# A layer norm of a layer norm taken from the first one's variance, ahead of differential attention, in a fused perceiver kernel on one Trainium2 core

## The chip, the cores and the metric

The kernel runs on one core of a Trainium2 chip. Its time is the device time of one launch in microseconds (us), the median of several runs. Everything is float32.

## The reference, cut to what matters

Six residual layers act on x, 128 sequences of 32 tokens with 256 columns; the context has 257 tokens of 256 columns for each sequence. The change lies at the entry of the fifth layer. There the layer's input is normalized twice: once by the outer residual step, and once more inside the layer, ahead of the differential attention.

```
def _layernorm(x, axis=-1, eps=1e-05):
    m = jnp.mean(x, axis=axis, keepdims=True)
    v = jnp.var(x, axis=axis, keepdims=True)
    return (x - m) / jnp.sqrt(v + eps)

def _L1_attn_ref(x, Wq, Wk, Wv, lq1, lq2, lk1, lk2, Wo, bo, ln1_g, ln1_b, ...):
    skip = x
    h = _layernorm(x, ln1_g, ln1_b)
    src2 = _diff_attn(h, Wq, Wk, Wv, lq1, lq2, lk1, lk2, Wo, bo)
    conn = skip + src2
    ...

x = x + _L1_attn_ref(_layernorm(x, axis=-1), ...)
```

The outer norm gives z = (x - m) / sqrt(v + eps). The inner norm, called h1 in the kernel, takes mean and variance of z again and is followed by a gain and a bias per column (ln1_g, ln1_b). z itself is needed too: it is the inner residual (skip).

## The kernel before, in words

The 4096 tokens are worked in eight groups of 512: four tiles of 128 tokens on the partitions (t = 0 to 3). For each group there is a `front` (cross attention, distance attention, the router, and a mixture of experts whose weights are loaded from memory), a `back` (two plain attentions and a feed-forward part, the differential attention, its feed-forward part, and the key memory), and a `side` (the feed-forward part of the differential attention's layer).

Each engine runs its own program, and each program is cut into slots by `yield`. The string `PERIOD` lists, for one period, in which order slots of the front (f), of the back (b) and of the side (s) are issued; all engines follow the same string. In a period the front of group k runs beside the back of group k - 1, so the last group's back runs alone. Within an engine the order is fixed: an instruction that waits holds everything behind it. Engines meet by counting semaphores; `V.step("h1", "var", p)` marks an instruction of VectorE (DVE), and `V["h1", "var", p]` is what another waits for. A, O and PE do the same for ScalarE (ACT), GpSimd (POOL) and TensorE (PE).

Norms of the back go in two parts, p = 0 (tiles 0 and 1) and p = 1 (tiles 2 and 3). For each part DVE takes `bn_stats` of each tile, `variance` (two `bn_aggr`, then variance plus eps into `veB`, line 1616), POOL takes the power -1/2 (`rstd`, line 565, into `rstdB`), and DVE scales the tiles with mean and root (`scaled_part`, line 1623).

Around the change the DVE does this for the back:

- `ffn("y2", ...)` (line 1969) adds the products of the feed-forward part to `xnB`, tile by tile, in five slots i = 0 to 4; under it the norm y3 runs. `more(p)` ends y3 with gain and residual sum, so that `xB` holds x, and takes z's statistics and variance.
- `first_of_layer(p)` scales z into `xnB`, takes statistics of `xnB` (line 1958) and their variance: this is h1's. `first_of_layer(0)` stands in slot i == 4, `more(1)` and the scaling of h1's first part into `hh` in the next slot, `first_of_layer(1)` in the one after, the scaling of h1's second part in the last.

PE turns `hh` (line 785, tile `sbuf`), ACT evicts it with gain and bias into `aTB` (line 1301), PE projects it with `wqkv` (line 790). ACT copies q and k (line 1485), SP writes them to memory and reads them back in another layout (lines 512 and 518, called the relay here), ACT spreads k into `k_diag` (line 1481, tile `work`), and PE forms the scores (line 1173).

Slots of the front that stand between these: the router's product and its evaluation on DVE (lines 1764 to 1776 in one slot, 1792 to 1836 in two more), the four gate and up products of the shared expert on PE (line 958), each read by ACT (line 1394) and by DVE (line 1782). POOL sends the 512 normalized rows to their experts' slots with eight indirect DMAs (line 607), once DVE has worked out the slots; in POOL's program they stand behind the slot of h1's second root. Behind them stand the adds `zb` (line 560), which add the output bias to `xnB`.

Of the kernel before, what the change touches and what calls it, by code (L numbers as in the profile page):

```python
# [24 lines left out]
ALU = mybir.AluOpType  # L25
# [5 lines left out]
T = 4  # L31
# [8 lines left out]
EPS = 1e-5  # L40
# [91 lines left out]
def build(nc, marks, dram):  # L132
    with ExitStack() as ctx:
        def sb(name, cols):
            return ctx.enter_context(nc.sbuf_tensor(name, [P, cols], F32))[:]
# [7 lines left out]
        def tiles(name, n=D):  # L143
            return sb(name, T * n).rearrange("p (t d) -> p t d", t=T)
# [14 lines left out]
        oTA = pair("oTA", D).rearrange("p s (k n) -> p s k n", k=KT)  # L159
        stA, mvA, veA, rstdA = tiles("stA", 6), tiles("mvA", 2), sb("veA", T), sb("rstdA", T)  # L160
        mrA, mrB = sb("mrA", T), sb("mrB", T)
        smA, riA, mxA = sb("smA", H), sb("riA", H), sb("mxA", H)
        pos, own = tiles("pos", 3), sb("own", 3)
        dist = tiles("dist", S)
# [15 lines left out]
        xnB = tiles("xnB")  # L180
# [6 lines left out]
        stB, mvB, veB, rstdB = tiles("stB", 6), tiles("mvB", 2), sb("veB", T), sb("rstdB", T)  # L187
        mx, sm, ri = pair("mx", 32), pair("sm", 32), pair("ri", 32)
        rs, nm, nm2 = sb("rs", T), sb("nm", T), sb("nm2", T)
# [29 lines left out]
        hh = sbuf[:, 0:T * D].rearrange("p (t d) -> p t d", t=T)  # L219
# [34 lines left out]
        pe_done, vec_done, act_done, pool_done = (sems[n] for n in names[:4])  # L254
# [15 lines left out]
        PE, V, A, O = (Steps(marks.setdefault("0" + e, {})) for e in "pvao")  # L270
# [73 lines left out]
        PARTS = dict.fromkeys(("y1", "y2", "n1", "n2"), (range(T - 1), range(T - 1, T)))  # L344
# [6 lines left out]
        def span(tag, p):  # L351
            tt = PARTS[tag][p]
            return slice(tt[0], tt[-1] + 1)
# [3 lines left out]
        def names_of(g):  # L357
            return [Of(c, g) for c in counts]
# [8 lines left out]
        def wait_scaled_of(V, A):  # L367

            def wait_scaled(e, tag, t):

                if t < HALF or tag in PARTS:
                    e.wait_ge(vec_done, V[tag, t])
                else:
                    e.wait_ge(act_done, A[tag, t])
            return wait_scaled

        with nc.Block() as block:
# [175 lines left out]
            def _(pool):  # L553
                def chains(g):
                    PE, V, A, O = names_of(g)
                    PE1, V1, A1, O1 = names_of(g - 1)
                    wait_scaled = wait_scaled_of(V, A)
                    xA = xB = xs3[g % 3]
                    def add(tag, t, out, a, b):
                        nc.gpsimd.tensor_tensor(out, a, b, ALU.add).then_inc(pool_done, O.step(tag, t))  # L560

                    def rstd(tag, p):
                        ve, out = (veA, rstdA) if tag in ("n1", "n2") else (veB, rstdB)
                        pool.wait_ge(vec_done, V[tag, "var", p])
                        nc.gpsimd.tensor_tensor(out[:, span(tag, p)], ve[:, span(tag, p)], mhalf[:, 0:len(PARTS[tag][p])],  # L565
                                                ALU.pow).then_inc(pool_done, O.step(tag, "rstd", p))

                    def norm(tag, ve, rstd, then=None):

                        pool.wait_ge(vec_done, V[tag, "var"])  # L570
                        nc.gpsimd.tensor_tensor(rstd, ve, mhalf[:, 0:T], ALU.pow).then_inc(pool_done, O.step(tag, "rstd"))
                        yield
                        if then:
                            then(0)
                        yield
                        if then:
                            then(1)
                        yield
# [44 lines left out]
                    def back():  # L623
# [33 lines left out]
                            yield  # L657
                        rstd("y3", 0)
                        yield
                        rstd("z", 0)  # L660
                        yield
                        rstd("y3", 1)
                        rstd("h1", 0)
                        yield
                        rstd("z", 1)
                        yield
                        rstd("h1", 1)
                        yield
                        for t in range(T):
                            wait_scaled(pool, "h1", t)  # L670
                            add("zb", t, xnB[:, t], xnB[:, t], w["bo2"])
                        for _ in range(1 + T + 1 + 9 + 2):
                            yield
# [17 lines left out]
                        for i in range(T + 2):  # L691
                            yield
                            yield
                            if i < T:
                                t = i
# [16 lines left out]
                            if 1 <= i <= T:  # L712
                                t = i - 1
# [18 lines left out]
                    def side():  # L732
# [15 lines left out]
                        yield  # L748

                    return front, back, side  # L750

                follow(chains)
# [806 lines left out]
            def _(v):  # L1559
                def chains(g):  # L1560
                    PE, V, A, O = names_of(g)
                    PE1, V1, A1, O1 = names_of(g - 1)
                    wait_scaled = wait_scaled_of(V, A)
                    xA = xB = xs3[g % 3]
                    vv = nc.vector

                    def own_steps():
                        v.wait_ge(vec_done, V.n)
# [41 lines left out]
                    def variance(tag, p):  # L1610
                        st, mv, ve = (stA, mvA, veA) if tag in ("n1", "n2") else (stB, mvB, veB)
                        for t in PARTS[tag][p]:
                            v.wait_ge(vec_done, V[tag, "st", t])
                            vv.bn_aggr(mv[:, t, :], st[:, t, :]).then_inc(vec_done, V.step())
                        own_steps()
                        vv.tensor_scalar(ve[:, span(tag, p)], mv[:, span(tag, p), 1], EPS, None, ALU.add).then_inc(  # L1616
                            vec_done, V.step(tag, "var", p))

                    def scaled_part(tag, p, src, dst):
                        mv, rs = (mvA, rstdA) if tag in ("n1", "n2") else (mvB, rstdB)  # L1620
                        v.wait_ge(pool_done, O[tag, "rstd", p])
                        for t in PARTS[tag][p]:
                            vv.tensor_scalar(dst[:, t, :], src[:, t, :], mv[:, t, 0:1], rs[:, t:t + 1], ALU.subtract,
                                             ALU.mult).then_inc(vec_done, V.step(tag, t))
# [248 lines left out]
                    def back():  # L1873
# [9 lines left out]
                        for i in range(T + 2):  # L1883
                            if i < T:
                                t = i
# [9 lines left out]
                            if i >= 2:  # L1895
                                t = i - 2
# [13 lines left out]
                        for i in range(T + 2):  # L1910
                            if 1 <= i <= T:
                                t = i - 1
# [4 lines left out]
                            if i < T:  # L1917
                                t = i
# [6 lines left out]
                            if i >= 2:  # L1925
                                t = i - 2
# [13 lines left out]
                        def more(p):  # L1940
                            scaled_part("y3", p, xnB, xnB)
                            for t in PARTS["y3"][p]:
                                v.wait_ge(vec_done, V["y3", t])
                                vv.tensor_tensor(xnB[:, t, :], xnB[:, t, :], w["g3"], ALU.mult).then_inc(vec_done, V.step("y3", "g", t))
                            for t in PARTS["y3"][p]:
                                v.wait_ge(pool_done, O["xbe3", t])
                                v.wait_ge(vec_done, V["y3", "g", t])
                                vv.tensor_tensor(xB[:, t, :], xB[:, t, :], xnB[:, t, :], ALU.add).then_inc(vec_done, V.step("x4", t))
                            for t in PARTS["z"][p]:
                                v.wait_ge(vec_done, V["x4", t])  # L1950
                                vv.bn_stats(stB[:, t, :], xB[:, t, :]).then_inc(vec_done, V.step("z", "st", t))
                            variance("z", p)

                        def first_of_layer(p):
                            scaled_part("z", p, xB, xnB)
                            for t in PARTS["h1"][p]:
                                v.wait_ge(vec_done, V["z", t])
                                vv.bn_stats(stB[:, t, :], xnB[:, t, :]).then_inc(vec_done, V.step("h1", "st", t))
                            variance("h1", p)

                        def ffn(tag, ready, dst, then):
                            for _ in range(FF // P):
# [14 lines left out]
                        def under_y2(i):  # L1977
                            if i == 2:
                                variance("y3", 0)
                            if i == 3:  # L1980
                                more(0)
                            if i == 4:
                                variance("y3", 1)
                                first_of_layer(0)
                        yield from ffn("y2", "y2b", xnB, under_y2)
                        more(1)
                        v.wait_ge(pe_done, PE["xpv", T - 1])
                        scaled_part("h1", 0, xnB, hh)
                        yield
                        first_of_layer(1)  # L1990
                        yield
                        scaled_part("h1", 1, xnB, hh)
                        yield

                        def less_maximum(i):
# [68 lines left out]
                        for i in range(T + 2):  # L2064
# [9 lines left out]
                            if i >= 2:  # L2074
                                t = i - 2
# [6 lines left out]
                        for i in range(T + 2):  # L2082
                            if i < T:
                                t = i
# [20 lines left out]
                            if 1 <= i <= T:  # L2105
                                t = i - 1
# [24 lines left out]
                            if 1 <= i <= T:  # L2131
                                t = i - 1
# [117 lines left out]
```

## Time and profile before

| | us |
|---|---|
| median of 3 runs | 3067.68 (3059.14 to 3075.49) |
| the profiled execution | 3069.27 |
| its span, first to last instruction | 3067.2 |
| PE busy | 2375.9 |
| DVE busy | 1821.0 |
| POOL busy | 904.1 |
| ACT busy | 890.3 |

The profile is one execution. Times in its rows are microseconds from the first instruction; a timeline merges neighbouring instructions of the same line, and gives in brackets how long the engine had been idle and what ended it. `x8` is the number of instructions in a row. The mean granted clock of PE is 0.889 of its full speed.

### The profile page before, as it was taken

What the parts mean: (1) busy time and instruction counts of PE and PEld (TensorE: products, weight loads), DVE (VectorE), ACT (ScalarE), POOL (GpSimd) and SP (SyncE); (2) the same over time, 40 slices, a digit from 0 to 9 for tenths busy, and PEclk for the clock granted to TensorE, in tenths of its full rate; (3) what the DMA queues carried; (4) which work ended last, traced back from release to release, by engine and by line L of the source; (5) the groups of instructions that cost most, each with busy time, mean ns of one, the idle gap of its engine ahead of it and who ended that gap; (6) DMA issues with size and microseconds to landing.
All of it is one profiled execution on the core that took longest, in us unless ns stands there. A gap on an engine that the chain in (4) does not pass through costs nothing. (4 is left out here: it accounts for less than half of the span.)

```text
span 3067.2 us, 47752 instructions
## 1 busy us (share of the span) xinstructions
PE 2375.9 (77%) x16712; PEld 1751.5 (57%) x16712; DVE 1821.0 (59%) x7158; ACT 890.3 (29%) x1949; POOL 904.1 (29%) x1124
## 2 busy tenths in 40 slices
PE   4795799768995789958997689957899488867544
PEld 2484468545774458735685457744587356743432
DVE  2413556765648548575667666485485756583557
ACT  1212342222422333223422334223332224222211
POOL 0102214322243224242143233342242322432152
PEclk8797999978997999969998799979999799986767
DMA  7274246330653326241463325433362414523100
GB/s 246 76 269 169 88 131 220 102 130 35 198 176 112 131 86 217 97 152 65 142 209 103 130 80 187 141 138 104 110 217 87 155 42 158 193 71 112 28 0 7
DMA packets 215213, 392.32 MB, mean 128 GB/s; under 512 B 83872, under 2 KB 168096, under 8 KB 189760
## 3 DMA queue, kind: packets, MB, share of 16 engines
q1 hardware_dynamic: 208832, 372.49, 35.9%
q0 software_dynamic: 6144, 16.79, 1.6%
q8 instruction: 134, 2.20, 0.3%
q14 instruction: 103, 0.84, 0.1%
HBM read 350.55 MB, written 38.67 MB: 127 GB/s over the span
## 5 line engine op out<-in xcount | busy, mean ns | idle before, releaser
L995 PE MATMUL ps<-xbT,stream 128*128 128x128 f32 x2560 | 314.2, 276 | 8.5 <-DMA stream<-in_experts 7.9
L995 PEld LDWEIGHTS ps<-xbT,stream 128*128 128x128 f32 x2560 | 303.2, 192 | 22.2 <-DMA stream<-in_experts 13.6
L565 POOL TENSOR_TENSOR rstdB<-veB,mhalf 128x2 f32<-128x2 f32 (+1 forms) x112 | 82.0, 732 | 626.2 <-DVE veB L1616 626.2
L335 POOL TENSOR_TENSOR hTB<-pb,sbuf 128x2048 f32<-128x2048 f32 x32 | 152.5, 4777 | 379.6 <-DVE pb L2029 379.6
L565 POOL TENSOR_TENSOR rstdA<-veA,mhalf 128x3 f32<-128x3 f32 (+1 forms) x32 | 23.2, 726 | 505.6 <-DVE veA L1616 505.6
L1008 PE MATMUL ps<-stream,hTA 128*128 128x256 f32 x640 | 152.5, 381 | 12.0 <-issue 7.6
L1220 PE MATMUL ps<-ident,work 128*50 128x128 f32 x32 | 12.0, 376 | 192.2 <-POOL work L728 127.5
L995 PE MATMUL ps<-xbT,ctxA 128*128 128x128 f32 x1280 | 157.7, 276 | 3.7 <-DMA ctxA<-in_experts 3.6
L995 PEld LDWEIGHTS ps<-xbT,ctxA 128*128 128x128 f32 x1280 | 151.4, 192 | 13.3 <-DMA ctxA<-in_experts 7.4
L1419 ACT COPY yb<-ps 128x256 f32<-128x256 f32 x120 | 44.3, 369 | 380.1 <-PE ps L1008 380.1
L1244 PE MATMUL ps<-aTB,w1a 128*128 128x256 f32 x512 | 126.6, 391 | 19.3 <-ACT work L1541 17.6
L1852 DVE TENSOR_TENSOR hTA<-ps,hTA 128x512 f32<-128x512 f32 x120 | 81.7, 686 | 98.0 <-PE ps L995 97.6
L1008 PEld LDWEIGHTS ps<-stream,hTA 128*128 128x128 f32 x640 | 115.4, 190 | 28.5 <-issue 16.1
L790 PE MATMUL ps<-cmat,aTB 128*128 128x512 f32 x256 | 121.0, 617 | 5.6 <-DVE sbuf L2102 5.6
L1244 PEld LDWEIGHTS ps<-aTB,w1a 128*128 128x128 f32 x512 | 96.7, 194 | 47.0 <-ACT work L1541 25.9
L1220 PEld LDWEIGHTS ps<-ident,work 128*50 128x50 f32 x32 | 3.7, 115 | 208.9 <-POOL work L728 206.9
L958 PE MATMUL ps<-aTA,stream 128*128 128x512 f32 x256 | 118.9, 609 | 4.8 <-DVE hTA L1782 4.8
L683 POOL TENSOR_TENSOR mx<-mx,mhalf 128x16 f32<-128x16 f32 x32 | 93.0, 2907 | 99.6 <-DVE mx L2049 99.5
L1123 PE MATMUL ps<-aTB,w1x 128*128 128x512 f32 x256 | 120.1, 605 | 0.9 <-ACT aTB L1301 0.9
L1253 PE MATMUL ps<-w2a,work 128*128 128x256 f32 x512 | 114.0, 381 | 7.4 <-ACT work L1541 7.4
L1411 ACT ACTIVATE hTA<-ps 128x512 f32<-128x512 f32 x120 | 71.7, 597 | 148.8 <-PE ps L995 147.7
L1133 PE MATMUL ps<-w2x,hTB 128*128 128x256 f32 x512 | 113.1, 379 | 0.8 <-ACT hTB L1466 0.8
(300 smaller groups left out, 5597.0 us busy)
## 6 DMA issues: line engine op xcount, KB each, us to landing
stream<-in_experts SPq DMA_DIRECT2D x88, 1024.0 KB, 5.2
stream<-in_experts SPq DMA_DIRECT2D x88, 512.0 KB, 6.0
ctxA<-in_experts SPq DMA_DIRECT2D x40, 1024.0 KB, 5.5
work<-in_ctxT SPq DMA_DIRECT2D x32, 1028.0 KB, 5.7
hTB<-in_ctxN SPq DMA_DIRECT2D x32, 1024.0 KB, 8.3
down<-in_experts SPq DMA_DIRECT2D x40, 512.0 KB, 6.6
ctxA<-in_ctxT SPq DMA_DIRECT2D x16, 1024.0 KB, 5.4
stream<-in_ctxT SPq DMA_DIRECT2D x16, 1024.0 KB, 8.7
```

The costliest lines, as they stand in the source:

```text
L335: return e.tensor_tensor(out.rearrange("p (a d h) -> p a d h", a=8, d=16), a.unsqueeze(2).broadcast_to([P, 8, 16, 16]), vals[:, t, :].rear ...
L565: nc.gpsimd.tensor_tensor(out[:, span(tag, p)], ve[:, span(tag, p)], mhalf[:, 0:len(PARTS[tag][p])], ALU.pow).then_inc(pool_done, O.step(t ...
L683: nc.gpsimd.tensor_tensor(mx[:, (i - 1) % 2, 0:16], mx[:, (i - 1) % 2, 16:32], mhalf[:, 0:16], ALU.pow).then_inc(pool_done, O.step("rms", ...
L790: ins = mm(out, aT[:, k, t * P:(t + 1) * P], wt[:, k, cols], start=k == 0, stop=k == KT - 1)
L958: ins = mm(ps[:, 2 * (f % 2) + u, :], up_down(w_up[0])[:, u, k, f * P:(f + 1) * P], aTA[:, k, :], start=k == 0, stop=k == KT - 1)
L995: ins = mm(ps[:, 2 * (b % 2) + u, f * P:(f + 1) * P], wu[:, u, k, f * P:(f + 1) * P], xbT[:, b % 2, k, :], start=k == 0, stop=k == KT - 1)
L1008: ins = mm(ps[:, 4, 0:D], hb[:, b % 2, f * P:(f + 1) * P], wd[:, f, :], start=f == 0, stop=f == HID // P - 1)
L1123: ins = mm(ps[:, 5 + f % 2, :], kt(w1)[:, k, f * P:(f + 1) * P], aTB[:, k, :], start=k == 0, stop=k == KT - 1)
L1133: ins = mm(ps[:, (7, 5)[t % 2], 0:D], hF[:, f, t * P:(t + 1) * P], w2v[:, f, :], start=f == 0, stop=f == FF // P - 1)
L1244: ins = mm(ps[:, bank, f % 2 * 2 * P:(f % 2 + 1) * 2 * P], kt("w1a")[:, k, f * P:(f + 1) * P], aTB[:, k, cols], start=k == 0, stop=k == KT ...
L1253: ins = mm(ps[:, bank, t % 2 * D:(t % 2 + 1) * D], hF2[:, f, t % 2 * P:(t % 2 + 1) * P], w2v[:, f, :], start=f == 0, stop=f == FF // P - 1)
L1852: vv.tensor_tensor(hb[:, b % 2, :], ps[:, 2 * (b % 2) + 1, :], hb[:, b % 2, :], ALU.mult).then_inc(vec_done, V.step("hid", b))
```

## The change

The mean of z is zero and its variance is v / (v + eps), so h1's norm of z is (x - m) times one root of v (1 + eps) + eps^2. The diff takes it so: `more(p)` forms that expression into a new buffer `veH` right after z's variance, POOL takes its root into `rstdH`, and `hh` is scaled from `xB` with z's mean. The statistics, the aggregation and the variance of `xnB` are gone. With this the places change. On POOL the h1 root of a part now stands ahead of z's root, one slot earlier than before. On DVE the first part of `hh` is scaled in slot i == 4 ahead of z, where the wait for `xpv` moves too, and the second part of `hh` is scaled one slot earlier than before, again ahead of z. The adds `zb` wait for z in place of h1.

```diff
--- before.py
+++ after.py
@@ -159,6 +159,7 @@
         oTA = pair("oTA", D).rearrange("p s (k n) -> p s k n", k=KT)
         stA, mvA, veA, rstdA = tiles("stA", 6), tiles("mvA", 2), sb("veA", T), sb("rstdA", T)
         mrA, mrB = sb("mrA", T), sb("mrB", T)
+        veH, rstdH = sb("veH", T), sb("rstdH", T)
         smA, riA, mxA = sb("smA", H), sb("riA", H), sb("mxA", H)
         pos, own = tiles("pos", 3), sb("own", 3)
         dist = tiles("dist", S)
@@ -560,7 +561,7 @@
                         nc.gpsimd.tensor_tensor(out, a, b, ALU.add).then_inc(pool_done, O.step(tag, t))
 
                     def rstd(tag, p):
-                        ve, out = (veA, rstdA) if tag in ("n1", "n2") else (veB, rstdB)
+                        ve, out = (veA, rstdA) if tag in ("n1", "n2") else (veH, rstdH) if tag == "h1" else (veB, rstdB)
                         pool.wait_ge(vec_done, V[tag, "var", p])
                         nc.gpsimd.tensor_tensor(out[:, span(tag, p)], ve[:, span(tag, p)], mhalf[:, 0:len(PARTS[tag][p])],
                                                 ALU.pow).then_inc(pool_done, O.step(tag, "rstd", p))
@@ -657,17 +658,17 @@
                             yield
                         rstd("y3", 0)
                         yield
+                        rstd("h1", 0)
                         rstd("z", 0)
                         yield
                         rstd("y3", 1)
-                        rstd("h1", 0)
-                        yield
+                        yield
+                        rstd("h1", 1)
                         rstd("z", 1)
                         yield
-                        rstd("h1", 1)
                         yield
                         for t in range(T):
-                            wait_scaled(pool, "h1", t)
+                            wait_scaled(pool, "z", t)
                             add("zb", t, xnB[:, t], xnB[:, t], w["bo2"])
                         for _ in range(1 + T + 1 + 9 + 2):
                             yield
@@ -1617,7 +1618,7 @@
                             vec_done, V.step(tag, "var", p))
 
                     def scaled_part(tag, p, src, dst):
-                        mv, rs = (mvA, rstdA) if tag in ("n1", "n2") else (mvB, rstdB)
+                        mv, rs = (mvA, rstdA) if tag in ("n1", "n2") else (mvB, rstdH if tag == "h1" else rstdB)
                         v.wait_ge(pool_done, O[tag, "rstd", p])
                         for t in PARTS[tag][p]:
                             vv.tensor_scalar(dst[:, t, :], src[:, t, :], mv[:, t, 0:1], rs[:, t:t + 1], ALU.subtract,
@@ -1950,13 +1951,8 @@
                                 v.wait_ge(vec_done, V["x4", t])
                                 vv.bn_stats(stB[:, t, :], xB[:, t, :]).then_inc(vec_done, V.step("z", "st", t))
                             variance("z", p)
-
-                        def first_of_layer(p):
-                            scaled_part("z", p, xB, xnB)
-                            for t in PARTS["h1"][p]:
-                                v.wait_ge(vec_done, V["z", t])
-                                vv.bn_stats(stB[:, t, :], xnB[:, t, :]).then_inc(vec_done, V.step("h1", "st", t))
-                            variance("h1", p)
+                            vv.tensor_scalar(veH[:, span("h1", p)], mvB[:, span("h1", p), 1], 1.0 + EPS, EPS * EPS, ALU.mult,
+                                             ALU.add).then_inc(vec_done, V.step("h1", "var", p))
 
                         def ffn(tag, ready, dst, then):
                             for _ in range(FF // P):
@@ -1981,15 +1977,15 @@
                                 more(0)
                             if i == 4:
                                 variance("y3", 1)
-                                first_of_layer(0)
+                                v.wait_ge(pe_done, PE["xpv", T - 1])
+                                scaled_part("h1", 0, xB, hh)
+                                scaled_part("z", 0, xB, xnB)
                         yield from ffn("y2", "y2b", xnB, under_y2)
                         more(1)
-                        v.wait_ge(pe_done, PE["xpv", T - 1])
-                        scaled_part("h1", 0, xnB, hh)
-                        yield
-                        first_of_layer(1)
-                        yield
-                        scaled_part("h1", 1, xnB, hh)
+                        yield
+                        scaled_part("h1", 1, xB, hh)
+                        scaled_part("z", 1, xB, xnB)
+                        yield
                         yield
 
                         def less_maximum(i):
```

## Rows read from the trace of the kernel before

**Rows 1.** The page's chain that ended last: shares of the span by engine.
```profile
PE 4%; DVE 3%; ACT 1%; issue 0%; POOL 0%; DMA 0%; POOLq 0%; DVEq 0%; ACTq 0%
```

**Rows 2.** Timeline of DVE, fourth group: start, us, line, op, out<-in, count, [idle <-releaser].
```profile
1464.36 0.73 DVE L1623 TENSOR_SCALAR xnB<-x,mvB,rstdB 128x256 f32<-128x256 f32 x2
1465.01 0.75 DVE L1958 BATCH_NORM_STATS2 stB<-xnB 128x6 f32<-128x256 f32 x2
...
1466.08 0.18 DVE L1764 COPY lg<-ps 128x32 f32<-128x32 f32 x1
...
1471.41 0.17 DVE L1616 TENSOR_SCALAR veB<-mvB 128x2 f32<-128x2 f32 x1
1471.50 0.74 DVE L1623 TENSOR_SCALAR sbuf<-xnB,mvB,rstdB 128x256 f32<-128x256 f32 x2
1472.34 0.19 DVE L1792 TENSOR_TENSOR comb<-msk,ex 128x32 f32<-128x32 f32 x1
...
1473.11 0.68 DVE L1782 TENSOR_TENSOR hTA<-ps,hTA 128x512 f32<-128x512 f32 x1
...
1477.59 0.73 DVE L1623 TENSOR_SCALAR xnB<-x,mvB,rstdB 128x256 f32<-128x256 f32 x2
...
1480.21 0.79 DVE L1623 TENSOR_SCALAR sbuf<-xnB,mvB,rstdB 128x256 f32<-128x256 f32 x2 [0.22 <-POOL rstdB L565]
```

**Rows 3.** Timeline of PE, two places ahead of the stretch and the stretch.
```profile
1207.79 1.13 PE L800 MATMUL ps<-wo,oTB 128*128 128x256 f32 x4 [1.09 <-ACT oTB L1334]
...
1410.92 0.44 PE L1093 MATMUL ps<-ident,pb 128*128 128x128 f32 x2 [1.54 <-DVE ri L1929]
...
1472.56 0.60 PE L785 MATMUL ps<-ident,sbuf 128*128 128x128 f32 x4
1473.85 3.70 PE L958 MATMUL ps<-aTA,stream 128*128 128x512 f32 x8 [0.69 <-DVE hTA L1782]
1480.74 1.12 PE L785 MATMUL ps<-ident,sbuf 128*128 128x128 f32 x4 [3.19 <-DVE sbuf L1623]
1483.02 8.82 PE L790 MATMUL ps<-wqkv,aTB 128*128 128x512 f32 x16 [1.17 <-ACT aTB L1301]
...
1506.90 1.07 PE L1173 MATMUL ps<-work,sbuf 32*32 32x128 f32 x32
```

**Rows 4.** Stretches: us, busy PE, PEld, DVE, ACT, POOL (x), PE's granted clock, DMA, GB/s.
```profile
1186.00:1210.00 24.00, 20.91 (x156) 19.27 (x156) 21.55 (x19) 5.44 (x14) 17.53 (x6) 1.00 0.81 284
1411.30:1418.10 6.80, 6.34 (x30) 3.48 (x28) 2.66 (x10) 0.89 (x3) 1.31 (x2) 0.50 0.42 157
1479.70:1486.40 6.70, 4.50 (x8) 2.19 (x9) 1.08 (x3) 1.50 (x4) 5.30 (x6) 0.50 1.00 405
```

**Rows 5.** Timeline of POOL, the same group.
```profile
1463.31 0.70 POOL L565 TENSOR_TENSOR rstdB<-veB,mhalf 128x2 f32<-128x2 f32 x1 [5.29 <-DVE veB L1616]
...
1480.36 1.08 POOL L607 DMA_INDIRECT x_slots<-hTA,slot  x1 [0.18 <-issue]
```

**Rows 6.** Timeline of ACT, the same group.
```profile
1481.46 1.50 ACT L1301 ACTIVATE aTB<-ps,lb,lg 128x128 f32<-128x128 f32 x4 [3.28 <-PE ps L785]
...
1499.59 4.90 ACT L1481 ACTIVATE work<-hTB,diag 128x256 f32<-128x256 f32 x12
```

**Rows 7.** Timeline of SP, the same group: one issue of the relay.
```profile
1494.55 0.47 SPq L518 DMA_DIRECT2D hTB<-qk_rows  x1
```

**Rows 8.** DMA issues of the stretch: out<-in, engine, count, KB, us to landing.
```profile
down<-in_experts SPq DMA_DIRECT2D x1, 512.0 KB, 10.1
...
hTB<-qk_rows SPq DMA_DIRECT2D x4, 128.0 KB, 2.7
```

**Rows 9.** Timeline of DVE, last group.
```profile
2853.95 0.17 DVE L1616 TENSOR_SCALAR veB<-mvB 128x2 f32<-128x2 f32 x1
...
2857.66 1.54 DVE L1623 TENSOR_SCALAR sbuf<-xnB,mvB,rstdB 128x256 f32<-128x256 f32 x2 [0.81 <-POOL rstdB L565]
```

**Rows 10.** Timeline of PE, last group.
```profile
2858.52 1.43 PE L785 MATMUL ps<-ident,sbuf 128*128 128x128 f32 x4 [2.91 <-DVE sbuf L1623]
```

## The prediction

> **What bounds the kernel now.** I read the chain of work that ended last first. It names no culprit: its largest shares are 4% on PE and 3% on DVE, spread over many lines [rows 1]. By the table above the span is 3067.2 us and its execution 3069.27, so 2.1 us lie around it; the median of the runs is 1.6 below that execution. The price of this change has to be read from its own stretch.
>
> So I read, engine by engine, the stretch of the fourth group of 512 tokens in which the h1 norm stands. DVE goes from 1464.36 to 1480.21 with hardly a pause: the back half's norms are interleaved with the front half's routing (lines 1764 to 1836) and its gate products (line 1782) [rows 2]. PE is short of work there. It waits 0.69 us for line 1782, then 3.19 us for the second half of `hh`, and 1.17 us more for ACT's eviction of it [rows 3]. All seven groups that have a front half beside them show this wait of 3.19 us; one row stands for them [rows 3]. **DVE, not the root on POOL, is late here**: DVE's own wait for the last root is 0.22 us [rows 2].
>
> Then comes the clock. Inside those waits PE's granted clock falls to the lower level, 1.2 GHz (0.50 in the stretch from 1479.7 to 1486.4, where 1.00 is 2.4 GHz) [rows 4]. The first sixteen projections of `wqkv` therefore take 8.82 us; eight of the same width took 3.70 before the fall [rows 3], so sixteen would take about 7.1, since each adds 0.43. Behind them PE works off its queue, and the scores start at 1506.90 with no wait in their row [rows 3]: they are late because PE is.
>
> **The change, part by part.** All positions are those of the fourth group.
>
> 1. Slot of i == 4, first half. Before, from 1464.36 to 1466.08, DVE does two z scalings, two bn_stats, two aggregations and one small op [rows 2]: 1.72 us. After, it does four scalings; two advance DVE by 1465.01 - 1464.36 = 0.65 [rows 2], so 1.30. The new `veH` op, one slot earlier, adds 0.08, the step from one such small op to the next independent instruction (1471.41 to 1471.50) [rows 2]. Gain 1.72 - 1.30 - 0.08 = 0.34.
>  Added wait: the h1 root stands ahead of the z root on POOL, and DVE, with the front's routing queued behind it, waits for both. The first z root now starts at 1463.31 and takes 0.70 [rows 5]; the h1 root starts 0.08 later, at 1463.39, and two at 0.70 end near 1464.9. The z scaling wants it at 1464.36 + 0.08 + 0.65 = 1465.09. Hidden, with 0.2 to spare; two roots at 0.8 would cost nothing, and at 0.95 about 0.2.
>
> 2. Next slot. The `hh` scaling of the first half (1471.50 to 1472.34) [rows 2] leaves it, and one `veH` op takes its place; the routing behind waits for that op's end. It starts at 1471.50 - 0.34 = 1471.16, takes 0.17 like the one before it [rows 2], and the front's work follows at about 1471.35 instead of 1472.34: 0.99 earlier, and with it the expert numbers and the slots.
>
> 3. PE's third shared tile waited for line 1782 until 1473.85 [rows 3]. That product ran from 1473.11 for 0.68 [rows 2]; 0.99 earlier it ends at 1472.80. PE's turn of the first half, 0.34 earlier, ends at 1472.56 + 0.60 - 0.34 = 1472.82 [rows 3]. So the tile runs from 1472.86 to 1476.56 instead of to 1477.55.
>
> 4. Slot after the routing. Before: z scaling at 1477.59, statistics, aggregation, a POOL root, line 1782, and only then `hh` at 1480.21 [rows 2]. After: `hh` comes first, at 1477.59 - 0.99 = 1476.60, its root long done. Its first tile is there 0.41 later, half a us after PE is free, so PE turns from 1477.06 instead of 1480.74 [rows 3]: **3.7 us earlier**. The 3.19 us wait shrinks to 0.5.
>
> 5. The clock. With 0.5 and about 1.36 us of waiting left, the fall may not come. From the turn's start the first tile's turn (half of 0.60) [rows 3], ACT's eviction of four pieces (1.50) [rows 6] and two handings over of about 0.1 lead to projections at 1479.06 instead of 1483.02: 4.0 earlier, and 1.36 after PE's turn ends. They take 7.1 instead of 8.82, 1.7 less: 5.7 in all. If the fall stays, 3.7. These are the two ends. Nearest rows: a wait of 1.09 at 1207.79 stood in a stretch at 1.00, while one of 1.54 ahead of 1410.92 was followed by 0.50 [rows 3, 4]. What is left here lies between. I take five groups at 5.7 and two at 3.7: 5.1 a group.
>
> 6. POOL's queue. The h1 root of the second half no longer stands ahead of the eight sends of rows to their slots, which began at 1480.36 behind it [rows 5]; they now follow the slots, over 4 us earlier. Their first reader on PE stands just ahead of the scores, which waited for nothing [rows 3], and the adds `zb` behind them come earlier as well. I cost this at nothing; what hides it is PE's queue, and were that gone, the sends would only be earlier.
>
> 7. What is late next: the relay of q and k through memory, from the `wqkv` tiles to `k_diag`. It starts up to 5.7 us earlier, into queues full of expert loads that start only 0.99 earlier. The third tile's k was issued at 1494.55 [rows 7] and takes 2.7 [rows 8], so it landed near 1497.3. ACT's last twelve spreads took 4.90 from 1499.59 [rows 6], and ended 2.4 before the scores. Were the relay not a moment earlier, the spreads would end at 1497.3 + 4.9 = 1502.2, and 4.7 of the gain would still stand; one us earlier, and 5.7 stands. So its bound lies inside the ends of step 5.
>
> 8. The last group has no front half. The `hh` scaling of the second half starts at 2857.66 after a wait of 0.81, and its two tiles take 1.54 beside POOL's adds, instead of the 0.73 at 1464.36 [rows 2, 9]. After: the slot before gains 0.34 as in step 1, the small op of 2853.95 [rows 9] comes at 2853.61, `veH` at 2853.69, the root after it from about 2853.95 to 2854.65, `hh` at 2854.7, and PE turns at 2855.15 instead of 2858.52 [rows 10]: 3.4.
>
> **The sum.** 7 x 5.1 + 3.4 = 39.1 us off 3069.27 is 3030.2, and 1.6 less for the median: **3029**. Everything behind the stretch waits on it, so I expect no later absorber.
>
> **The rivals.**
> (a) The clock falls as before in every group: 7 x 3.7 + 3.4 = 29.3, and 3038. For it: the wait ahead of 1410.92 [rows 3]. Against: the longest wait goes.
> (b) DVE and POOL get in each other's way, since the sends now start while DVE still scales. Two scalings beside POOL's adds took 1.54 instead of 0.73 [rows 9]; at that price 0.8 a group is lost, 7 x 4.3 + 3.4 = 33.5, and 3034. Against: the two `hh` scalings at 1480.21 ran beside the first send and took 0.79 [rows 2, 5].
>  The Trainium skill, page "SBUF — State Buffer", section "Who interferes with whom", says that VectorE and GpSimd share one pair of ports, which one instruction holds to its end while the other is blocked. It would make (b) the rule; the adds of the last group agree with it, the first send hardly does.
> (c) Only the removed work counts, because something else holds `hh` or the projections: then two bn_stats and what follows them go from each half. In the first half that is 1466.08 - 1465.01 = 1.07 [rows 2], in the second the same, less 0.08 for each small op: 2.0 a group, 16 over eight: 3052. Against: PE's waits name DVE.
> (d) Slower: the relay's DMAs queue behind the expert loads. Before, an expert's last load took 10.1 us to land [rows 8] and a relay 2.7. If both hops took 10.1, k of the third tile would land at 1497.3 + 7.4 + 7.4 - 5.7 = 1506.4 and the scores would come at 1511.3, 4.4 later than now; 7 x 4.4 - 3.4 = 27.4 more gives 3095. It decides from 1502.0 on for that landing. Against: the loads start several us ahead of the relay, and the 2.7 was measured close behind them.
>
> **How the numbers follow.** Forecast 0.57 (3029), (a) 0.18, (b) 0.08, (c) 0.13, (d) 0.04. The runs shown lie up to 8.5 us from their median, and I put 10 on either side. The best case is 7 x 5.7 + 3.4 = 43.3, so 3024, less 10 is 3014; (a) with 10 added is 3048. The range 3014 to 3048 takes in the forecast, (a) and (b) and leaves out (c) and (d). A measurement of this kernel tells about 0.5%, 15 us, from no change. Faster by more than that (under 3052.3) are the forecast, (a), (b) and a third of (c): 0.87; within it the rest of (c): 0.09; slower (d): 0.04.
>
> **What would show it.** Right: PE's wait for `hh` near 0.5 in the first seven groups; the granted clock at 1.00 through the sixteen projections, and these in 7.1 us; sends ahead of `hh`'s second half; the scores about 5 us sooner behind the router's product; the last group 3.4 shorter. Wrong: a clock that still falls (a), scalings of 0.8 beside sends (b), a wait of PE for another releaser (c), `k_diag` waiting for DMA and PE for it (d).

## The result, and the profile after

Over four runs of each kernel the median went from 3070.52 to **3025.49 us**, a ratio of 0.985 with a 95% interval of 0.981 to 0.988. The forecast was 3029, range 3014 to 3048. The profiled execution took 3031.33 (span 3029.2), against the 3030.2 that the sum gave for it. A second comparison (e0 below) gave 0.988 [0.986, 0.991], so the gain is some 1.2 to 1.5%. One launch of e0 (5114.62) and one of e5 (3329.40) stand far off all others and are left out of the ratios.

The page after: a span of 38.0 us less. DVE lost 64 instructions (7158 to 7094: four statistics and four aggregations in each of eight groups) and 16.2 us of work (1821.0 to 1804.8), less than half of what the span lost.

```profile
span 3029.2 us, 47688 instructions
...
PE   2368.8 (78%) x16712; PEld 1750.2 (58%) x16712; DVE 1804.8 (60%) x7094; ACT 892.0 (29%) x1949; POOL 902.7 (30%) x1124
```

DVE of the changed kernel in the same group, with the columns of [rows 2]. `veH`, `rstdH` and the source `x` mark the new h1 norm:

```profile
1453.36 0.73 DVE L1624 TENSOR_SCALAR sbuf<-x,mvB,rstdH 128x256 f32<-128x256 f32 x2
1454.01 0.73 DVE L1624 TENSOR_SCALAR xnB<-x,mvB,rstdB 128x256 f32<-128x256 f32 x2
1454.65 0.18 DVE L1765 COPY lg<-ps 128x32 f32<-128x32 f32 x1
...
1460.05 0.16 DVE L1954 TENSOR_SCALAR veH<-mvB 128x2 f32<-128x2 f32 x1
1460.32 0.21 DVE L1793 TENSOR_TENSOR comb<-msk,ex 128x32 f32<-128x32 f32 x1
...
1461.12 0.68 DVE L1783 TENSOR_TENSOR hTA<-ps,hTA 128x512 f32<-128x512 f32 x1
...
1465.59 0.73 DVE L1624 TENSOR_SCALAR sbuf<-x,mvB,rstdH 128x256 f32<-128x256 f32 x2
1466.24 0.76 DVE L1624 TENSOR_SCALAR xnB<-x,mvB,rstdB 128x256 f32<-128x256 f32 x2
```

To compare positions I count from the end of PE's last product of `y2` in the group, 1462.92 before and 1451.86 after. The first row is of the kernel before, the second of the changed one:

```profile
1459.31 3.62 PE L1133 MATMUL ps<-w2x,hTB 128*128 128x256 f32 x16
```

```profile
1448.24 3.62 PE L1134 MATMUL ps<-w2x,hTB 128*128 128x256 f32 x16
```

The routing (line 1764, now 1765) moved from +3.16 to +2.79, the product behind `veH` (1792, now 1793) from +9.42 to +8.46. The second half of `hh` is scaled ahead of z, without a wait for its root.

PE in the fourth group, and its like in the third, where the clock held:

```profile
1461.12 0.60 PE L786 MATMUL ps<-ident,sbuf 128*128 128x128 f32 x4
1461.85 3.70 PE L959 MATMUL ps<-aTA,stream 128*128 128x512 f32 x8
1466.05 0.77 PE L786 MATMUL ps<-ident,sbuf 128*128 128x128 f32 x4 [0.50 <-DVE sbuf L1624]
1468.09 8.83 PE L791 MATMUL ps<-wqkv,aTB 128*128 128x512 f32 x16 [1.27 <-ACT aTB L1302]
...
1491.97 1.08 PE L1174 MATMUL ps<-work,sbuf 32*32 32x128 f32 x32
```

```profile
1114.26 0.76 PE L786 MATMUL ps<-ident,sbuf 128*128 128x128 f32 x4 [0.50 <-DVE sbuf L1624]
1116.29 7.13 PE L791 MATMUL ps<-wqkv,aTB 128*128 128x512 f32 x16 [1.27 <-ACT aTB L1302]
```

The wait of 3.19 [rows 3] is 0.50, the one for the eviction 1.27 instead of 1.17. The two groups wait alike to the hundredth, yet the sixteen projections take 8.83 in one and 7.13 in the other. The granted clock of the two stretches (the number behind the five busy times, as in [rows 4]) says why:

```profile
1115.70:1124.90 9.20, 8.61 (x20) 3.91 (x21) 0.09 (x1) 2.88 (x6) 7.65 (x10) 1.00 1.00 391
1467.50:1476.70 9.20, 8.61 (x16) 3.74 (x17) 0.08 (x1) 2.29 (x5) 7.65 (x10) 0.81 1.01 404
```

The sends on POOL, against 1480.36 in [rows 5], and the relay on SP, whose second row is the first read of the written rows:

```profile
1464.54 1.08 POOL L608 DMA_INDIRECT x_slots<-hTA,slot  x1 [2.88 <-DVE high L1831]
1465.93 0.97 POOL L608 DMA_INDIRECT x_slots<-hTA,slot  x1 [0.30 <-issue]
```

```profile
1471.68 2.83 SPq L513 DMA_DIRECT2D qk_rows<-hTB  x2
1478.53 0.36 SPq L519 DMA_DIRECT2D hTB<-qk_rows  x1
```

The first send is 4.8 us earlier in the group (+17.44 to +12.68). The relay's first write keeps its reader waiting for 1478.53 - 1471.68 = 6.85; before, it was 1490.27 - 1487.34 = 2.93:

```profile
1487.34 2.09 SPq L512 DMA_DIRECT2D qk_rows<-hTB  x2
1490.27 0.36 SPq L518 DMA_DIRECT2D hTB<-qk_rows  x1
```

This table gives the stretch in every run. "Turn" is the mean start of PE's turn of the second half of `hh`; "scores" is the start of line 1173's products (1174 after), summed over the first seven groups. All count from the end of `y2`'s last product in their group.

```
run                 turn    PE waits:     sixteen       clock    scores,   change    last
                            hh  eviction  projections   fell in  7 groups  to before group
before              17.81  3.19  1.2      8.82 to 9.72  7 of 7    309.21     -       32.70
after               14.2   0.50  1.27     7.13 / 8.83   4 of 7    276.28   -32.93    29.19
e0 (after again)    14.20  0.51  1.27     7.13 / 8.83   3 of 7    275.15   -34.06    29.06
e1 old places       15.40  1.74  1.27     8.54 to 8.83  7 of 7    288.25   -20.96    29.46
e2 old work         15.28  0.50  1.27     7.13 / 8.83   3 of 7    283.67   -25.54    30.26
e4 hh 2 us late     16.2   2.46  1.27     8.65 to 9.95  7 of 7    298.89   -10.32    29.85
e3 sends late       14.20  0.50  1.27     7.13 / 8.83   3 of 7    274.27   -34.94    29.15
e5 filled           14.20  0.07  filled   7.13          0 of 7    269.21   -40.00    30.23
e6 filled, late     14.20  0.07  filled   7.13          0 of 7    269.24   -39.97    29.84
e7 before, filled   17.81  0.19  filled   7.13          0 of 7    294.20   -15.01    32.65
```

After against before: 32.93 in seven groups and 3.51 in the last make 36.4 of the 38.0 us that the span lost. Nearly all of the gain lies where the forecast put it.

### The profile page after: what moved, and what is told of

Same layout as the page of the kernel before. It is cut to its first block and busy times, and to the rows that moved or that the text cites. A ratio compares the mean times of both kernels' runs of the same rounds, so it can differ in the third digit from the quotient of the medians.

```text
span 3029.2 us, 47688 instructions
## 1 busy us (share of the span) xinstructions
PE 2368.8 (78%) x16712; PEld 1750.2 (58%) x16712; DVE 1804.8 (60%) x7094; ACT 892.0 (29%) x1949; POOL 902.7 (30%) x1124
## 5 line engine op out<-in xcount | busy, mean ns | idle before, releaser
L566 POOL TENSOR_TENSOR rstdB<-veB,mhalf 128x2 f32<-128x2 f32 (+1 forms) x96 | 70.0, 743 | 486.8 <-DVE veB L1617 486.8
L1009 PEld LDWEIGHTS ps<-stream,hTA 128*128 128x128 f32 x640 | 115.4, 190 | 28.5 <-issue 16.2
```

The source lines that it names most:

```text
L1009: ins = mm(ps[:, 4, 0:D], hb[:, b % 2, f * P:(f + 1) * P], wd[:, f, :], start=f == 0, stop=f == HID // P - 1)
```

## The experiments

My theory: the gain is PE's, made by the new place of `hh` and the clock together. The rivals: the removed work alone, or the transfers, set it. By time only e4 and e7 are told apart from e0; the intervals of the others overlap its interval, so the comparisons among the changed kernels rest on the stretch in each one's profiled execution.

**Removal without the new places (e1).** The changed statistics, but scalings and roots back in their old slots (the wait for `xpv` and the one of the adds `zb`, left out here, go back too).

```diff
 POOL:  rstd("y3", 0) | rstd("z", 0) | rstd("y3", 1)
+       rstd("h1", 0) | rstd("z", 1) | rstd("h1", 1)
 DVE, i == 4:
-    scaled_part("h1", 0, xB, hh)
     scaled_part("z", 0, xB, xnB)
 after more(1):
+    scaled_part("h1", 0, xB, hh)
     yield
-    scaled_part("h1", 1, xB, hh)
     scaled_part("z", 1, xB, xnB)
     yield
+    scaled_part("h1", 1, xB, hh)
```

> The new root (veH, rstdH, hh scaled from xB, second statistics gone) in the old places: on DVE z first, hh's first part behind more(1), hh's second part in its old, last slot; on POOL the h1 roots in their old slots. Theory (DVE's order at hh is worth as much as the removed work): DVE reaches the routing 0.9 us earlier, but hh's second part stands behind line 1782 of the third shared tile, which needs ACT and PE first; so PE turns it some 2.3 us earlier than before instead of 3.6, with a wait of about 1.8 instead of 0.5, and the clock falls in most groups. 7 x 2.3 + 3.4 for the last group = 19.5 us, 3051. Rival (only the removed work counts, the places do nothing): the time of the changed kernel, 3025, and a turn 3.6 us earlier.

Measured: 0.990 [0.988, 0.992] of before, 30 us less. PE of e1:

```profile
1464.16 0.76 PE L786 MATMUL ps<-ident,sbuf 128*128 128x128 f32 x4 [1.74 <-DVE sbuf L1624]
1466.19 8.58 PE L791 MATMUL ps<-wqkv,aTB 128*128 128x512 f32 x16 [1.27 <-ACT aTB L1302]
```

The wait for `hh` only shrinks from 3.19 to 1.74, and the clock falls in all seven groups. In this stretch e1 gains 21.0 + 3.2 = 24.2 us and the changed kernel 36.4, so the places matter and removal alone is not the whole. But removal alone is worth 3.0 a group and 24.2 in all, two thirds of the gain, where I expected 19.5. The time doesn't show the difference: e1's profiled span, 3029.4, equals the changed kernel's 3029.2. It lost 37.8 us, of which 13.6 lie outside the stretch. Nearly all of these stand between the scores of one group and `y2` of the next: 2130.8 us there against 2143.8 before. DVE was as busy there as before (1420.0 and 1419.2), but PE, with as many instructions, was busy for 1710.5 us against 1726.3: its mean granted clock there was 0.92 against 0.91. That the edit has a part in this is not shown.

**New places with the old amount of work (e2).** Behind each z scaling DVE does the statistics again, for nobody.

```diff
+def dead_statistics(p):
+    for t in PARTS["h1"][p]: vv.bn_stats(stD[:, t, :], xB[:, t, :])...
+    for t in PARTS["h1"][p]: vv.bn_aggr(mvD[:, t, :], stD[:, t, :])...
+    vv.tensor_scalar(veD[...], mvD[...], EPS, None, ALU.add)...
 i == 4, and after more(1) with p = 1:
     scaled_part("h1", p, xB, hh)
     scaled_part("z", p, xB, xnB)
+    dead_statistics(p)
```

> The changed kernel with its places, but with the old statistics kept as dead work: two bn_stats, two aggregations and one small op into spare buffers behind each z scaling. Theory: the dead work of the first half puts the routing 0.7 us later than before, so hh's second part is 2.6 us earlier than before instead of 3.6; the dead work of the second half stands behind hh and costs nothing. PE's wait for hh stays near 0.5, since PE's shared tiles are as late as hh. 7 x 2.6 + 2.3 for the last group = 20.5, and up to 1.7 a group where the clock stays: 3040 to 3050. Rival (the removed work is the gain): no gain, 3070.

Measured: 0.993 [0.990, 0.995], 23 us less, in the range that the theory gave. PE of e2:

```profile
1455.26 0.41 PE L1016 MATMUL ps<-cum,ones 128*128 128x40 f32 x2 [1.14 <-DVE cum L1778]
...
1464.19 0.76 PE L787 MATMUL ps<-ident,sbuf 128*128 128x128 f32 x4 [0.51 <-DVE sbuf L1625]
```

Here PE waits 1.14 for the routing, as the first half's statistics stand ahead of it on DVE, and then 0.51 for `hh`, as in the changed kernel: both sides of the turn are late, and it comes 1.08 later than there.

The two parts don't add: 24.2 and 25.54 + 2.44 = 28.0 apart, 36.4 together. The turns say why. Against before, the turn is 2.41 earlier in e1, 2.53 in e2 and 3.61 in the changed kernel: 1.33 is counted twice. It is the second half's statistics, which stood ahead of `hh`:

```profile
1478.23 0.75 DVE L1958 BATCH_NORM_STATS2 stB<-xnB 128x6 f32<-128x256 f32 x2
...
1479.31 0.68 DVE L1782 TENSOR_TENSOR hTA<-ps,hTA 128x512 f32<-128x512 f32 x1
```

They took 1479.31 - 1478.23 = 1.08, and the wait for the root behind them 0.22 [rows 2]: 1.30. e1 removes them, e2 moves `hh` ahead of them, and either way they are gone from the path. Most of the rest lies in the sixteen projections, whose mean was 9.13 before, 8.69 in e1, 7.85 in e2 and 8.10 in the changed kernel, as the clock fell in seven, seven, three and four groups.

**The second half of `hh` late by dead work (e4).** Six statistics go ahead of its scaling, all else as changed.

```diff
     yield
+    for i in range(6): vv.bn_stats(stD[:, i, :], xB[:, HALF + i % 2, :])...
     scaled_part("h1", 1, xB, hh)
```

> The changed kernel with six dead bn_stats (2.0 us) on DVE right ahead of the scaling of hh's second part; everything earlier is as in the changed kernel. Theory (PE waits for exactly this scaling): PE's wait grows from 0.5 to 2.5, the clock falls in all seven groups, and each group loses 2.0 us, the three where the clock stayed 1.7 more, the last group 2.0: 14 + 5 + 2 = 21 us slower than the changed kernel, 3046. Rival (something later, as the relay of q and k, already holds the scores): under 0.7 us a group, 3030 at most.

Measured: 0.995 [0.993, 0.997] of before, 0.7% above e0. PE of e4:

```profile
1472.52 0.76 PE L787 MATMUL ps<-ident,sbuf 128*128 128x128 f32 x4 [2.46 <-DVE sbuf L1625]
1474.55 9.95 PE L792 MATMUL ps<-wqkv,aTB 128*128 128x512 f32 x16 [1.27 <-ACT aTB L1303]
```

PE's wait grows by 1.96, the clock falls in every group, and the scores come 22.6 us later than in the changed kernel (298.89 against 276.28). That is what the theory asked for: in these seven groups nothing absorbs a late `hh`. The last group, where I expected 2.0, lost 0.66 (29.85 against 29.19); its turn came only 1.07 later, since DVE had waited 0.81 for the root there and the dead work fills that wait.

**The sends held back (e3).** POOL waits with the eight sends until ACT has copied q and k of the second tile out of PSUM.

```diff
+    if g: pool.wait_ge(act_done, A1["qk", 1])
     for t in range(T): for j in range(NPICK): nc.gpsimd.indirect_dma_start(xs, ...
```

> The changed kernel, but POOL sends the rows to their slots only after ACT has copied the second tile's q and k, some 10 us later. Theory (the early sends gain nothing and only crowd the relay): the first relay transfer lands in 3 to 4 us instead of 6.8, the spreads of k wait for nothing, the scores start at the same time within 0.3 us, and the time is that of the changed kernel within 0.3%. Rival (the sends' earlier start is part of the gain): PE waits for the sent rows ahead of the first turned block, 1 us a group or more, 7 us slower.

Measured: 0.989 [0.987, 0.991], which e0's interval overlaps. POOL and SP of e3, in its own fourth group:

```profile
1461.53 1.08 POOL L610 DMA_INDIRECT x_slots<-hTA,slot  x1 [11.57 <-ACT hTB L1488]
```

```profile
1459.02 2.09 SPq L513 DMA_DIRECT2D qk_rows<-hTB  x2
1464.08 0.36 SPq L519 DMA_DIRECT2D hTB<-qk_rows  x1
```

The relay's first hop takes 5.06 instead of 6.85, where I expected 3 to 4, yet the sum of the scores lies only 0.9 below e0's, where e0 itself lies 1.1 below after's. No score waits for the spreads in e3. Where the sends start makes no difference to the time that can be told here.

**The changed kernel once more (e0).** No edit; it stands beside the next three kernels on the same chip.

> The changed kernel once more, beside the runs of this call, so that the others have it on the same chip. Its ratio to the kernel before should lie in the interval of its first runs, 0.981 to 0.988, and PE's two waits should again be 0.50 and 1.27 in the first seven groups, with the clock falling in about half of them.

Measured: 0.988 [0.986, 0.991]; the clock fell in three groups instead of four.

**The waits filled (e5).** PE does unused products into a free bank where it waited: one of 256 columns ahead of the turn, two of 512 and 256 ahead of the projections. Each such product stands as two instructions in the trace, as does each product of `wqkv`.

```diff
+def keep_on(widths):
+    if g == G - 1: return
+    ...
+    for n in widths: ins = mm(ps[:, 7, 0:n], aTB[:, 0, 0:P], kt("wqkv")[:, 0, 0:n], ...)
 for p in range(2):
+    if p == 1: keep_on((256,))
     turn_norm(...)
+keep_on((512, 256))
 pe.wait_ge(act_done, A["h1", "T", T - 1])
```

> The changed kernel, with PE multiplying into an unused bank in its two waits (one product of 256 columns ahead of hh's second part, one of 512 and one of 256 ahead of the wqkv projections; not in the last group); nobody reads them. Theory (these two waits make the clock fall): it stays at 1.00 in all seven groups, the sixteen projections take 7.1 us everywhere, and about four groups gain 1.7 us each: 7 us off the changed kernel, 0.2%. Where the clock stays the spreads of k wait for the relay, and that may hold the scores back by up to 0.3 us. Rival (the fall has another cause): four groups still take 8.8 us, and the added products cost 0.1 us a group.

Measured: 0.986 [0.983, 0.989]. PE of e5, the granted clock of that stretch, and ACT's last twelve spreads (as in [rows 6]):

```profile
1453.25 0.59 PE L1150 MATMUL ps<-wqkv,aTB 128*128 128x256 f32 x2
1453.91 0.76 PE L786 MATMUL ps<-ident,sbuf 128*128 128x128 f32 x4
1454.51 1.46 PE L1150 MATMUL ps<-wqkv,aTB 128*128 128x512 f32 x4
1455.94 7.13 PE L791 MATMUL ps<-wqkv,aTB 128*128 128x512 f32 x16
...
1478.15 1.07 PE L1186 MATMUL ps<-work,sbuf 32*32 32x128 f32 x32
```

```profile
1454.00:1465.00 11.00, 11.00 (x29) 5.07 (x30) 1.44 (x4) 3.89 (x9) 9.16 (x11) 1.00 1.00 387
```

```profile
1473.21 4.89 ACT L1494 ACTIVATE work<-hTB,diag 128x256 f32<-128x256 f32 x12 [2.20 <-DMA hTB<-qk_rows]
```

The clock holds in all seven groups and the scores gain another 5.9 us on e0. The last group, which has no unused product, was 1.2 longer: the relay's first hop took 4.15 there against 2.75 in e0, and the spreads waited 1.52 for it against 0.36. By time the intervals of e5 and e0 overlap, so the gain of e5 stands in the trace and is not proven by time. It also shows the next bound: the spreads wait 2.20 for the relay and end at 1478.10, 0.05 ahead of the scores.

**Filled, and the sends held back (e6).** The edits of e5 and e3 together.

> The filled waits of the other kernel of this call, and the sends held back until ACT has copied the second tile's q and k. Theory: the clock stays and the relay lands 1 to 2 us sooner behind its start, so no score waits for k; the scores come 22.2 us behind the start of the projections in all seven groups, and the time is 7 to 9 us under the changed kernel's. Rival (the relay is bound by the expert loads, not by the sends): the spreads wait as with early sends.

Measured: 0.987 [0.984, 0.989], scores as in e5. The spreads waited 0 to 1.78 for the relay, against 1.1 to 2.2 in e5: the sends slow the relay (its first hop took 7.2 on the mean of the seven groups in e5 and 5.0 here), at no cost to the scores. Of the scores' time nothing more is to be had by holding them back.

**The kernel before with its waits filled (e7).** As e5, with four unused products (512, 512, 512, 256) ahead of the turn.

> The kernel before, unchanged on DVE and POOL, with PE's waits at the h1 norm filled in the same way (three products of 512 columns and one of 256 ahead of hh's second part, one of 512 and one of 256 ahead of the projections). This prices the clock by itself. Theory: hh comes when it came, PE turns it 17.8 us behind the feed-forward part as before, but the clock stays at 1.00 and the sixteen projections take 7.1 instead of 9.1 on the mean: 7 x 2.0 = 14 us, 3058. Rival (the clock at the projections is not on the path, since the relay or the spreads hold the scores): no change.

Measured: 0.994 [0.992, 0.996], 18 us less than before. PE and the clock of e7:

```profile
1465.32 0.77 PE L785 MATMUL ps<-ident,sbuf 128*128 128x128 f32 x4 [0.19 <-DVE sbuf L1635]
1465.92 1.46 PE L1149 MATMUL ps<-wqkv,aTB 128*128 128x512 f32 x4
1467.35 7.13 PE L790 MATMUL ps<-wqkv,aTB 128*128 128x512 f32 x16
```

```profile
1465.00:1476.00 11.00, 10.81 (x29) 4.96 (x29) 0.58 (x2) 3.85 (x8) 8.84 (x10) 1.00 0.96 344
```

`hh` comes no sooner (turn at 17.81 as before), and the scores still gain 15.0 us, 2.1 a group. That is the price of the fallen clock alone, without the change.

## Why the prediction was right, and where it was not

- **Steps 1 to 3** (slot of i == 4, routing, third shared tile): forecast 0.34, 0.99 and 1.0 earlier, measured 0.37, 0.96 and 0.94 (the tile at 1461.85, +9.99, against 1473.85, +10.93). The two roots stayed hidden: the routing's row shows no wait.
- **Step 4** (`hh` ahead): forecast a turn 3.7 earlier with a wait of 0.5, measured 3.6 and 0.50.
- **Step 5** (the clock) holds the term that was mis-sized. Its two ends were good: the three groups in which the clock stayed gained 5.4 to 6.2 (forecast 5.7), the four in which it fell 3.6 to 4.5 (forecast 3.7). But I took five groups at 5.7 and two at 3.7, a mean of **5.1; measured 4.7**, with three and four (e0: four and three, 4.9). The seven groups therefore gave 32.9 and not 35.7. The wait ahead of the projections was guessed as 1.36 and was 1.27; that decided nothing, since identical waits went both ways.
- **Step 6** (sends): over 4 us earlier and worth nothing, as forecast; e3 shows it. What they cost the relay is in step 7.
- **Step 7** (relay): the bound lay inside the ends, but closer than I had it. I priced the relay at its old durations; the first hop went from 2.93 to 6.85. Over the seven groups it took 2.9 on the mean before, 6.3 after and 4.2 with the sends held back (e3), so holding them back takes two of the added 3.3 us off. For the rest stands the DMA share of 1.01 beside its start: the relay's first write is issued 5.3 us behind the last expert load (`down`, 1466.35) where it was 9.0 before (1478.35). That the loads make it was argued, not tried. In one of after's groups the scores waited for the spreads (in two of e0's, up to 0.38, and in three of e2's, up to 0.93), and e5 comes within 0.05 of it:

```profile
787.16 1.08 PE L1174 MATMUL ps<-work,sbuf 32*32 32x128 f32 x32 [0.26 <-ACT work L1482]
```

- **Step 8** (last group): forecast 3.4, measured 3.5.
- **The sum**: 39.1 forecast, 36.4 in these stretches and 38.0 in the span. The remaining 1.5 came from elsewhere, so that the profiled time agrees better than its terms do is luck. The median lies 5.8 below the profiled execution, not the 1.6 that I took over from before; four runs of after reached from 3005.11 (mean granted clock 0.905) to 3031.33 (0.891), so how close the median came is in part luck too.

The rivals. **(a)** "the clock falls everywhere" is refuted by three groups of seven, though it was nearer than its 0.18: four fell. **(b)**, contention beside the sends, is refuted: the two `hh` scalings at 1465.59 ran beside sends in 0.73, and the send from 1465.93 took 0.97. The Trainium skill, page "SBUF — State Buffer", section "Who interferes with whom", gives VectorE and GpSimd one shared pair of ports, and says that one blocks while the other holds it. The sends here show no such blocking; the z scaling of the last group, beside POOL's adds, does, with 1.39 against 0.73:

```profile
2820.02 0.74 DVE L1624 TENSOR_SCALAR sbuf<-x,mvB,rstdH 128x256 f32<-128x256 f32 x2 [0.81 <-POOL rstdH L566]
2820.83 1.39 DVE L1624 TENSOR_SCALAR xnB<-x,mvB,rstdB 128x256 f32<-128x256 f32 x2
```

**(c)**, only the removed work counts, falls by e2, which keeps that work and gains 23 us. Its size was also wrong: removal alone gave 3.0 a group at the scores (e1) and not 2.0. **(d)**, the relay behind the expert loads, was right that the relay slows (2.93 to 6.85 for its first hop), but it asked for scores 4.4 later, and they came 4.7 earlier and waited for it in one group, 0.26.

What stays open: why the clock falls in some groups and holds in others whose waits are equal, and how much of the relay's longer hop the expert loads make.

## What to carry to other kernels

Price a removal and a move apart and then together: where both take the same instructions off the path to a step, the gains don't add. Where a wait of the matrix engine is shortened but not closed, forecast its clock as a mix of both levels with wide counts, and look whether unused products can fill what is left. When an engine speeds up, price the next transfer by the queue that it now starts in, not by its old duration.

## What was not expected of the hardware

- With waits of 0.50 and 1.27 us, equal to 0.02, the granted clock fell in 13 of 28 groups (after, e0, e2, e3; e2 waits 1.14 more for the routing some 9 us ahead of the turn, and fell in three of seven as e0 and e3 did). With 1.74 or 2.46 ahead of the same 1.27 it fell in 14 of 14, with the waits filled in 0 of 21.
- The unused products of e7 made the same kernel 0.6% faster. The Trainium skill, page "TensorE: Matmul & The Clock Gate", section "A second HAM failure mode: psum-queue depth-cycling", tells of a kernel whose clock swung because the engine idled briefly but often between groups of products; e5 and e7 agree, with 7.13 against 8.83 for the same sixteen projections.
